# A two-layer vision tower on eight cores: ScalarE and VectorE exchange their halves of a PSUM copy, and the steps are reordered

## The diff under test

The two copies of `store_probs` are exchanged: ScalarE now copies bank 1 (64 tokens, 512 elements a partition) and VectorE bank 6 (34 tokens, 272 elements a partition), each behind the semaphore of its own bank. On TensorE ten `idle_front` matmuls stand ahead of the first product (`tok_part, 0, 0, 2`) where three stood; in all, the front has 34 such matmuls (22 before). The three `idle_end` matmuls are gone, and 51 `idle` ones stay. The lists of steps of all five engines are in a new order; no other function is changed. Of the lists, only the start of TensorE's and of VectorE's is shown.

```diff
 # ScalarE
             def store_probs(j, u, hh):
 
                 if hh == 0:
                     at_least(act, S["pv_ready"], 4 * j + u - 1)
-                act.wait_ge(S["pt_down"], 8 * j + 2 * u + hh + 1)
-                nc.scalar.activation(turned(u % 2, hh)[:, :, :, UP:CH], fresh(bank[6], DOWN),
+                n = 8 * j + 2 * u + hh + 1
+                act.wait_ge(S["pt_up"], n)
+                nc.scalar.activation(turned(u % 2, hh)[:, :, :, 0:UP], fresh(bank[1], UP),
                                      ACT.Copy).then_inc(S["pt_act"], 1)
 # VectorE
             def store_probs(j, u, hh):
 
                 if hh == 0:
                     at_least(dve, S["pv_ready"], 4 * j + u - 1)
-                dve.wait_ge(S["pt_up"], 8 * j + 2 * u + hh + 1)
-                V.tensor_copy(turned(u % 2, hh)[:, :, :, 0:UP], fresh(bank[1], UP)).then_inc(S["pt_dve"], 1)
+                n = 8 * j + 2 * u + hh + 1
+                dve.wait_ge(S["pt_down"], n)
+                V.tensor_copy(turned(u % 2, hh)[:, :, :, UP:CH], fresh(bank[6], DOWN)).then_inc(S["pt_dve"], 1)
 # TensorE, its list of steps
-                    (idle_front, 1, 2), (idle_front, 2, 2), (tok_part, 0, 0, 2), (tok_part, 0, 2, 4),
-                    (idle_front, 2, 2), (tok_part, 0, 4, 6), (idle_front, 1, 2), (setup_a, 0), (setup_a, 1),
-                    (h0_turn, 0), (idle_front, 4, 2), (setup_a, 2), (setup_a, 3), (idle_front, 1, 2),
+                    (idle_front, 2, 2), (idle_front, 1, 2), (idle_front, 1, 2), (idle_front, 3, 2), (idle_front, 3, 2),
+                    (tok_part, 0, 0, 2), (idle_front, 1, 2), (idle_front, 2, 2), (idle_front, 1, 2),
+                    (tok_part, 0, 2, 4), (tok_part, 0, 4, 6), (idle_front, 4, 2), (idle_front, 1, 2), (h0_turn, 0),
+                    (idle_front, 1, 2), (idle_front, 2, 2), (setup_a, 0), (idle_front, 4, 2), (setup_a, 1),
...
-                    (l3_w, 3), (l3_in, 3, 0), (l3_in, 3, 1), (l3_wi, 3), (idle_end, 3), (l3_out, 2), (l3_out, 3),
+                    (l3_in, 3, 1), (l3_wi, 3), (l3_out, 2), (l3_out, 3),
 # VectorE, its list of steps
-                    (neg_max, 0, 1, 2), (neg_max, 0, 1, 3), (store_probs, 0, 0, 0), (attn_apply, 1),
-                    (store_probs, 0, 0, 1), (setup_u, 3), (neg_max, 0, 2, 0), (neg_max, 0, 2, 1),
+                    (store_probs, 0, 0, 0), (neg_max, 0, 1, 2), (neg_max, 0, 1, 3), (store_probs, 0, 0, 1),
+                    (attn_apply, 1), (neg_max, 0, 2, 0), (neg_max, 0, 2, 1), (setup_u, 3), (neg_max, 0, 2, 2),
...
```

More of the change, by code:

```diff
@@ L426, in _ @@
             for step, *at in (
[L427 to L436, removed]
+                    (write_v, 0), (next_x, 2), (read_v, 0, 0), (next_x, 3), (write_v, 1), (read_v, 1, 0),
+                    (write_ctx, 0, 0), (read_v, 0, 1), (write_ctx, 0, 2), (write_ctx, 0, 1), (write_ctx, 0, 3),
+                    (write_ctx, 1, 0), (read_ctx, 0, 0), (read_v, 1, 1), (write_ctx, 1, 1), (write_v, 2),
+                    (read_v, 2, 0), (write_ctx, 1, 2), (write_ctx, 1, 3), (read_ctx, 0, 1), (write_v, 3),
+                    (read_v, 2, 1), (read_v, 3, 0), (write_ctx, 2, 0), (write_ctx, 2, 1), (read_v, 3, 1),
+                    (write_ctx, 2, 2), (read_ctx, 1, 1), (read_ctx, 1, 0), (write_ctx, 2, 3), (read_ctx, 2, 0),
+                    (write_ctx, 3, 0), (write_ctx, 3, 1), (read_ctx, 2, 1), (write_ctx, 3, 2), (read_ctx, 3, 0),
+                    (write_ctx, 3, 3), (write_comb, 0), (read_ctx, 3, 1), (spread_comb, 0), (write_comb, 1),
+                    (spread_comb, 1), (write_comb, 2), (spread_comb, 2), (write_comb, 3), (spread_comb, 3),
+                    (store_out, 0), (store_out, 1), (store_out, 2), (store_out, 3),
             ):
@@ L530, in _ @@
                     (fold_probs, 1, 0, 1), (fold_probs, 1, 1, 0), (fold_probs, 1, 1, 1), (fold_probs, 1, 2, 0),
-                    (fold_probs, 1, 2, 1), (fold_probs, 1, 3, 0), (rstd_pow, 3, "a"), (fold_probs, 1, 3, 1),
-                    (fold_probs, 2, 0, 0), (fold_probs, 2, 0, 1), (fold_probs, 2, 1, 0), (fold_probs, 2, 1, 1),
+                    (fold_probs, 1, 2, 1), (fold_probs, 1, 3, 0), (fold_probs, 1, 3, 1), (fold_probs, 2, 0, 0),
+                    (rstd_pow, 3, "a"), (fold_probs, 2, 0, 1), (fold_probs, 2, 1, 0), (fold_probs, 2, 1, 1),
@@ L538, in _ @@
[L538 to L542, removed]
+                    (rstd_pow, 2, "m"), (norm_apply, 2, "m"), (sum_experts, 0, 1), (sum_experts, 0, 2),
@@ new lines, in _ @@
+                    (sum_experts, 0, 3), (rstd_again, 0), (rstd_pow, 0, "3"), (rstd_pow, 3, "m"), (norm_apply, 3, "m"),
+                    (sum_experts, 1, 1), (sum_experts, 1, 2), (base_attn, 0), (sum_experts, 1, 3), (rstd_pow, 1, "3"),
+                    (rstd_again, 1), (sum_experts, 2, 1), (base_attn, 1), (rstd_pow, 0, "5"), (sum_experts, 2, 2),
+                    (sum_experts, 2, 3), (rstd_pow, 2, "3"), (rstd_again, 2), (base_mlp, 0), (base_attn, 2),
+                    (sum_experts, 3, 1), (rstd_pow, 1, "5"), (rstd_pow, 0, "6"), (base_ffn, 0), (sum_experts, 3, 2),
@@ L547, in _ @@
+                    (rstd_pow, 2, "6"), (finish_pair, 0), (base_mlp, 3), (route, 1), (finish_pair, 1), (base_ffn, 2),
+                    (rstd_pow, 3, "6"), (base_ffn, 3), (route, 2), (finish_pair, 2), (route, 3), (finish_pair, 3),
             ):
@@ L1032, in _ @@
-                    (ff2, 3, 2), (ff2, 3, 3), (turn_l3, 0), (turn_l2, 1), (l1_kt, 2), (moe_out, 3), (l1_g, 2),
-                    (l2_in, 1, 0), (idle, 1, 7), (idle, 1, 7), (l1_qm, 2), (l2_in, 1, 1), (idle, 1, 7), (idle, 1, 7),
-                    (idle, 3, 7), (l2_out, 1), (l1_mt, 2), (l3_w, 0), (idle, 1, 7), (turn_l1, 3), (idle, 2, 7),
-                    (l1_attn, 2), (idle, 2, 7), (l3_wi, 0), (l1_k, 3), (idle, 5, 7), (idle, 5, 7), (idle, 4, 7),
-                    (l1_kt, 3), (idle, 1, 7), (idle, 1, 7), (turn_l2, 2), (turn_l3, 1), (l1_g, 3), (l2_in, 2, 0),
@@ L1037, in _ @@
-                    (l2_in, 2, 1), (l1_qm, 3), (idle, 2, 7), (l3_in, 0, 0), (l1_mt, 3), (l2_out, 2), (l1_attn, 3),
-                    (l3_w, 1), (l3_in, 0, 1), (idle, 3, 3), (l3_wi, 1), (idle, 3, 7), (l3_in, 1, 0), (l3_out, 0),
-                    (idle, 1, 7), (turn_l2, 3), (idle, 4, 7), (l2_in, 3, 0), (l2_in, 3, 1), (idle, 1, 3),
-                    (l3_in, 1, 1), (turn_l3, 2), (idle, 1, 3), (idle, 1, 3), (l2_out, 3), (l3_w, 2), (l3_in, 2, 0),
-                    (idle, 1, 3), (idle, 4, 3), (l3_wi, 2), (idle, 2, 3), (l3_out, 1), (turn_l3, 3), (l3_in, 2, 1),
@@ new lines, in _ @@
+                    (setup_a, 2), (setup_a, 3), (idle_front, 1, 2), (idle_front, 4, 2), (setup_biases, 0),
+                    (setup_biases, 1), (turn_a, 0), (idle_front, 1, 2), (setup_biases, 2), (setup_biases, 3),
+                    (g_mm, 0, 0), (v_mm, 0), (setup_kqv,), (g_mm, 0, 1), (setup_u, 0), (tok_part, 1, 0, 2),
+                    (setup_u, 1), (scores, 0, 0), (scores, 0, 1), (tok_part, 1, 2, 4), (tok_part, 1, 4, 6),
+                    (idle_front, 2, 6), (setup_u, 2), (h0_turn, 1), (scores, 0, 2), (turn_probs, 0, 0, 0),
@@ new lines, in _ @@
+                    (scores, 0, 3), (turn_probs, 0, 0, 1), (scores, 0, 4), (setup_u, 3), (scores, 0, 5), (turn_a, 1),
+                    (turn_probs, 0, 1, 0), (weigh_v, 0, 0), (g_mm, 1, 0), (turn_probs, 0, 1, 1), (turn_ctx, 0, 0),
+                    (v_mm, 1), (scores, 0, 6), (turn_probs, 0, 2, 0), (g_mm, 1, 1), (tok_part, 2, 0, 2),
+                    (weigh_v, 0, 1), (turn_probs, 0, 2, 1), (scores, 0, 7), (scores, 1, 0), (turn_probs, 0, 3, 0),
+                    (turn_ctx, 0, 1), (tok_part, 2, 2, 4), (scores, 1, 1), (turn_probs, 0, 3, 1), (weigh_v, 0, 2),
@@ new lines, in _ @@
+                    (tok_part, 2, 4, 6), (turn_ctx, 0, 2), (h0_turn, 2), (scores, 1, 2), (turn_probs, 1, 0, 0),
+                    (scores, 1, 3), (weigh_v, 0, 3), (turn_probs, 1, 0, 1), (scores, 1, 4), (turn_ctx, 0, 3),
+                    (turn_a, 2), (scores, 1, 5), (turn_probs, 1, 1, 0), (v_mm, 2), (weigh_v, 1, 0),
+                    (tok_part, 3, 0, 2), (turn_probs, 1, 1, 1), (g_mm, 2, 0), (scores, 1, 6), (turn_ctx, 1, 0),
+                    (turn_probs, 1, 2, 0), (g_mm, 2, 1), (weigh_v, 1, 1), (tok_part, 3, 2, 4), (tok_part, 3, 4, 6),
@@ new lines, in _ @@
+                    (turn_ctx, 1, 1), (turn_probs, 1, 2, 1), (scores, 1, 7), (scores, 2, 0), (turn_probs, 1, 3, 0),
+                    (h0_turn, 3), (weigh_v, 1, 2), (scores, 2, 1), (turn_probs, 1, 3, 1), (turn_ctx, 1, 2),
+                    (scores, 2, 2), (turn_probs, 2, 0, 0), (weigh_v, 1, 3), (turn_probs, 2, 0, 1), (scores, 2, 3),
+                    (turn_a, 3), (turn_ctx, 1, 3), (scores, 2, 4), (v_mm, 3), (turn_probs, 2, 1, 0), (scores, 2, 5),
+                    (weigh_v, 2, 0), (turn_probs, 2, 1, 1), (g_mm, 3, 0), (scores, 2, 6), (turn_ctx, 2, 0),
@@ new lines, in _ @@
+                    (turn_probs, 2, 2, 0), (g_mm, 3, 1), (weigh_v, 2, 1), (turn_probs, 2, 2, 1), (scores, 2, 7),
```

(133 more changed lines are left out.)

131 lines of the change are left out of this document (10 added, 121 removed).

## What the kernel has to compute

```python
h = patches @ W.T + b                              # 768 -> 64 per token
h = h + attention(layernorm(h))                    # 8 query heads, one shared k and v
h = h + moe(layernorm(h))                          # 8 experts, top 2, hidden 256
h = h + linear_attention_and_mlp(layernorm(h), h)  # 8 heads of 32, rank 4; MLP hidden 256
h = h + routed_mlp(h)                              # 97 of 196 tokens get an MLP

# attention, the part that the change is about
scores = einsum('bhsd,bdt->bhst', q, k) * scale    # (batch, 8, 196, 196)
attn   = softmax(scores, axis=-1)
ctx    = einsum('bhst,btd->bhsd', attn, v)
```

## Where the time went without the edit

| what | before |
|---|---|
| median of three runs | 237.88 us (236.32 to 237.98) |
| profiled execution | 237.06 us, span of its slowest core 235.2 us |
| spans of the 8 cores | 232.2 to 235.2 us; core 5 the longest |
| mean granted TensorE clock | core 5 0.990; the others 0.996 to 1.000 |
| granted clock of core 5, 0 to 10 us, 10 to 20 us, 20 to 30 us | 0.94, 0.89, 1.00 |
| busy over the span | TensorE 96%, VectorE 78%, ScalarE 62%, GpSimd 45% |
| busy 40 to 100 us (of 60) | TensorE 59.7, VectorE 58.2, ScalarE 44.5 us |
| chain that ended last | TensorE 74%, VectorE 12%, issue 4%, GpSimd 3%, DMA 3%, ScalarE 2% |

### One profiled run, no edit

How to read it: one execution, slowest core, us unless ns; L and a number is a source line. 1 busy time by engine, 2 the same in 40 slices (tenths; PEclk the granted TensorE clock), 3 DMA queues, 4 the chain that set the end, 5 groups by cost and what they waited for, 6 DMA issues and landing times.

```text
span 235.2 us, 5731 instructions; the slowest of 8 cores (232.2 to 235.2 us)
## 1 busy us (share of the span) xinstructions
PE 225.0 (96%) x2052; PEld 158.7 (67%) x2052; DVE 183.7 (78%) x638; ACT 144.9 (62%) x354; POOL 106.9 (45%) x156
## 2 busy tenths in 40 slices
PE   7599989999999999999999999999999999999994
PEld 4376765666566666666666757676775867779774
DVE  1034598999999999989873667888888899989594
ACT  2002668777768787886537566865865985386740
POOL 6010285048826374655703176333334663426552
PEclk9799999999999999999999999999999999999999
DMA  5997610145314020542454606060051000000001
GB/s 160 282 332 267 199 29 22 42 113 198 98 41 108 0 80 27 148 103 71 125 137 120 139 5 136 4 137 4 0 104 35 3 1 0 3 0 3 0 24 49
DMA packets 12540, 19.67 MB, mean 84 GB/s; under 512 B 2456, under 2 KB 9792, under 8 KB 11872
## 3 DMA queue, kind: packets, MB, share of 16 engines
q1 hardware_dynamic: 12512, 19.31, 30.0%
HBM read 15.25 MB, written 4.06 MB: 82 GB/s over the span
## 4 chain that ended last, share of the span: by engine, by line
PE 74%; DVE 12%; issue 4%; POOL 3%; DMA 3%; ACT 2%; POOLq 0%; SPq 0%; DVEq 0%
PE bank L557 59%; PE bank L703 4%; PE bank L730 4%; DMA x_px<-in_x_dram 3%; PE bank L653 3%; PE bank L705 2%; POOL prob L494 1%; DVE pack_experts L1371 1%; DVE st L1347 1%; ACT prob L1070 1%; DVE ql L1263 1%; DVE mv L1350 1%; DVE x3b L1592 1%; DVE ctx_sb L1263 1%; DVE prob_t L1541 1%
## 5 line engine op out<-in xcount | busy, mean ns | idle before, releaser
L1070 ACT ACTIVATE prob<-bank,nmax 98x196 f32<-98x196 f32 x128 | 45.6, 436 | 14.6 <-DVE nmax L1390 14.3
L462 POOL TENSOR_TENSOR hid<-prob 98x392 f32<-98x392 f32 x32 | 29.1, 909 | 37.1 <-ACT prob L1070 23.1
L1390 DVE TENSOR_REDUCE nmax<-bank 98x2 f32<-98x392 f32 x64 | 33.4, 554 | 2.2 <-PE bank L557 1.7
L1129 ACT ACTIVATE hid<-bank,pack_late 128x392 f32<-128x392 f32 x44 | 23.5, 584 | 10.5 <-PE bank L557 10.4
L557 PE MATMUL bank<-x_a,g_sb 64*98 64x196 f32 x256 | 28.5, 340 | 1.0 <-ACT prob L1070 1.0
L557 PE MATMUL bank<-x_in,w_hi 128*128 128x392 f32 x64 | 24.5, 383 | 0.3 <-DVE ctx_sb L1263 0.3
L557 PE MATMUL bank<-prob_t,v_tok 98*64 98x392 f32 x128 | 24.6, 505 | 0.0
L1400 DVE COPY prob_t<-bank 98x512 f32<-98x512 f32 x32 | 21.8, 681 | 2.3 <-PE bank L703 2.3
L703 PEld LDWEIGHTS bank<-pack_tok,prob 64*98 64x98 f32 x256 | 16.8, 123 | 8.4 <-ACT prob L1070 4.7
L557 PEld LDWEIGHTS bank<-x_a,g_sb 64*98 64x98 f32 x256 | 19.7, 162 | 3.9 <-issue 3.6
L557 PE MATMUL bank<-x_in,w_lo 128*128 128x392 f32 x64 | 21.7, 339 | 0.0
(11 more groups left out here) (208 smaller groups left out, 508.7 us busy)
## 6 DMA issues: line engine op xcount, KB each, us to landing
x_px<-in_x_dram SPq DMA_DIRECT2D x3, 1176.0 KB, 7.9
ctx_scratch<-ctx_sb SPq DMA_DIRECT2D x16, 196.0 KB
ctx_r<-ctx_scratch SPq DMA_DIRECT2D x8, 392.0 KB, 4.7
x_px<-comb_scratch SPq DMA_DIRECT2D x4, 392.0 KB, 6.4
g_sb<-comb_scratch SPq DMA_DIRECT2D x4, 392.0 KB, 6.0
pack_experts<-in_experts_dram SPq DMA_DIRECT2D x1, 1536.0 KB, 20.0
pack_late<-in_late_dram SPq DMA_DIRECT2D x1, 1277.5 KB, 12.7
x_px<-in_x_dram SPq DMA_DIRECT2D x1, 784.0 KB, 7.7
```

The source lines that it names most:

```text
L462: nc.gpsimd.tensor_tensor(f, p[:, :, 0:CH], p[:, :, CH:TOK], ALU.add).then_inc(S["halved"], 1)
L1070: last = nc.scalar.activation(prob[c][0:CH, n * TOK:(n + 1) * TOK], bank[b][0:CH, i * TOK:(i + 1) * TOK], ACT.Exp, bias=nmax[c][:, n:n + 1])
L1129: nc.scalar.activation(hidden(EP * j + ep, q % 4), ff1_bank(j, q)[:, 0:PAIR], ACT.Relu, bias=b1_c[:, q:q + 1]).then_inc(S["relu_done"], 1)
L1390: V.tensor_reduce(nmax[c][:, n:n + 3:2], bank[slot_banks("q", j, s // 2)[k % 2]][0:CH, 0:PAIR].rearrange("p (n t) -> p n t", n=2), AX_X, A ...
```

## A guess before measuring

It took a loop of maxima, exponentials, transposes and copies, with VectorE lacking slack, to bound the attention stage, and the slowest core's clock dip to cost time at the front: 237.88 - 2.0 - 1.5 = 234.4 us, range 231.0 to 238.0.

## Timing with the edit

Faster: a run takes 0.79% less time than it did.

The changed kernel takes 235.73 us (median of 20 executions, 234.97 to 239.26) against 237.93 us of the kernel before (20 executions, 236.03 to 241.44). The ratio is 0.9921, with a 95% interval of 0.9897 to 0.9944: 0.8% faster, about 1.9 us. Medians are of all executions; ratios, intervals and the executions called compared leave out slow ones (over 1.5% above the fastest of the same kernel, or with one die held back at a lower clock).

The account below looks back on a forecast made before the run.

Parts of the forecast that it names:

- The front: Before the first product: seven more unread matmuls fill 2.3 us, the slowest core's clock dip mostly goes, about 1.5 us gained.
- The attention stage: About 30 to 120 us: relieving VectorE recovers about 2.5 of 4.7 us hidden wait, less 0.5 us, so 2.0 us.
- The copies: In the attention stage: 32 exchanged copies give VectorE back about 8 us and add about 6.4 us to ScalarE.
- The new order: Later reorderings of the engines' lists of steps: counted as nothing.
- The strongest way to the other side: Attention stage: 32 exponential delays of 0.2 us, half exposed, front gives nothing: about 241 us; slower by over 1%, 0.14.
- TensorE's busy time: In the attention stage: looks full but hides short waits behind modelled matmul ends; its weight load shows 4.7 us idle.

## Afterwards

### Why the prediction came out near the time, and which of its steps failed

The prediction was 234.4 us, with a range of 231.0 to 238.0 and 0.58 for faster by over 1%. The kernel took 235.73 us, a ratio of 0.9921 (0.9897 to 0.9944): faster, inside the range, by 0.8% instead of 1.5%.

The main cause of the gain is the clock of the slowest core at the front. On core 5 of the profiled execution before, TensorE idled 2.37 us before its first product, its granted clock fell to 0.50, and the 16 matmuls of the product took 2.88 us instead of 1.55. In 14 of the 20 executions compared some core had a mean clock below 0.994, and one that had it ended last. With the seven further unread matmuls alone added to the kernel before, this happened in 0 of 10 (over all executions 3 of 13, against 23 of 29), and the time fell by 0.6% (ratio 0.9937, 0.9896 to 0.9978). With these seven taken out of the kernel after, it happened in 10 of 12, and the time was that of before (ratio 0.9996, 0.9950 to 1.0042).

**The front, forecast at 1.5 us: held, though by a sum that was off.** The front alone gave 0.63% of 237.6 us, which is 1.5 us (0.5 to 2.5 by the interval). The prediction said that the seven matmuls, at 0.33 us each, would fill 2.3 us of idle time. Ten matmuls took 2.24 us where three took 1.00, so the seven filled 1.24 us. They only shortened the idle time: up to 1.9 us remained on the cores of the profiled execution after, and yet no clock fell at the front. That the shorter wait was enough was luck as far as the sum goes. How much is left depends on when each core's data comes, 7.7 to 9.6 us there.

**The attention stage, forecast at 2.0 us: 1.2 us of it came, and not by the step given.** The forecast took 8 us of work off VectorE, saw exponentials that TensorE's weight loads had waited 4.7 us for, and counted a good half of that wait as gain. The copies cost what was forecast: VectorE's 272 elements took 0.43 us, ScalarE's 512 took 0.61. But the copies exchanged alone gave no gain (ratio 1.0012, 0.9968 to 1.0057), though VectorE's busy time in the stage fell from 87.7 to 81.5 us. From the first row maximum to the last product with v a core at full clock took 93.3 us instead of 92.7, although the weight load's wait fell from 4.7 to 3.0 us. In the kernel after, the stage took 91.5 us, 1.2 less than before, while that wait was still 4.2 us. So the wait by which the term was sized does not measure what the stage can gain.

**The new order, counted as nothing: wrong.** With the copies put back in the new order the kernel took 1.67% longer than before (1.0100 to 1.0234), and the stage 94.1 us instead of 92.7. About half of that time went with a core that lost its clock; the typical core took 2.0 us more. The exchange and the new order are worth something only together: the old lists went better with the old copies (92.7 against 93.3 us) and the new lists with the new ones (91.5 against 94.1). Which steps of the new order matter was not run.

**The strongest way to the other side** was ScalarE delaying exponentials behind its longer copies, at 241 us. Its mechanism is there when the copies are exchanged in the old order: TensorE's matmuls waited 1.8 us for exponentials instead of 0.9. In the kernel after, TensorE's matmuls show no such wait over the same stretch. Its price was too high: the exchange alone lengthened the stage by 0.6 us.

**A cost that was left out:** besides those seven, four more unread matmuls stand between the first product and the first row maximum, and the pieces there are reordered. From the first product to the first row maximum a core at full clock took 24.7 - 8.5 = 16.2 us after and 24.1 - 8.5 = 15.6 us before. These 0.6 us take back half of what the attention stage gave; whether the four matmuls or the new order of the pieces cost them was not run. Nothing shows behind the stage, where three unread matmuls were removed: from the last product with v to the end it was 116.0 us before and 116.2 after on these cores. The typical core so gained 0.7 us (233.25 to 232.6), not 2.0; that and the 1.5 us of the front do not simply add in the time, because the slowest of eight cores is not always the one with the dip.

So the total of 3.5 us was too large, by the stage and by the cost left out, and the time came out inside a range that is 7 us wide.

TensorE's busy time was only half a guide here. From the first row maximum to the end of the last product with v it was 91.9 of 93.2 us before, 91.9 of 93.8 with the copies exchanged alone and 91.9 of 94.6 with the copies put back in the new order: both losses stand as idle time. In the kernel after it was 91.1 of 92.0 us. Of the 1.2 us gained, 0.4 had been idle time and 0.8 had stood as busy time, with the same steps and one unread matmul more. So the prediction was right that TensorE's busy time hid waits. The Trainium skill, page "Perfetto Trace Analysis", section "Identifying the Most-Contended Engine", says that matmul busy time is no good measure of how close TensorE is to its limit; the 0.8 us agree.

### What to carry to other kernels

When the slowest of several cores sets the time, look at every core's clock and span before looking at the mean work: a dip that hits one core in eight can be worth more than a stage that all share. Where TensorE waits for the first data, unread matmuls up to that point are nearly free; here seven of them gave 0.6%, while the typical core took 233.5 us with them alone and 233.25 without. Where every engine has a fixed list of steps, moving work between engines and reordering the lists is one change: test the four combinations, since here each half alone made the stage longer.
